# Two cross-attention layers on one core: keys and values of layer 1 projected in eight groups inside the first eight steps of layer 0

## The chip, the core and the metric

The kernel runs on one core of one Trainium2 chip. The core has five engines with instruction streams of their own: TensorE (PE, matmuls into the eight PSUM banks), VectorE (DVE), ScalarE (ACT), GpSimd (POOL) and SyncE (SP), which here only issues DMAs. They wait for each other by semaphores. The metric is the device time of one execution in microseconds; lower is better.

## What is computed

Two layers of the same form, the second on the output of the first. B = 2 batches, 2048 rows, C = 512, context of 128 tokens with 1024 channels, 16 heads of 64:

```python
q = x @ Wq                       # (2, 2048, 512) @ (512, 1024)
k = ctx @ Wk                     # (2, 128, 1024) @ (1024, 1024)
v = ctx @ Wv
logits = einsum('bhqd,bhkd->bhqk', q, k) * 64 ** -0.5 + col_bias   # bias on the columns of a few tokens
probs = softmax(logits, axis=-1)
out = einsum('bhqk,bhkd->bhqd', probs, v)
x = out @ Wo + bo + x
```

Keys and values depend on the context alone, so those of layer 1 can be computed at any time before layer 1 begins.

## The kernel before

**Precision.** Most operands are split in two parts, `hi` (a cast to fp32r by ScalarE) and `lo` (what is left of it, a subtraction by VectorE). A product is then three matmuls: hi x hi, lo x hi, hi x lo.

**Prologue.** The list `TILES` gives the order of 36 weight tiles of 128 x 1024 (512 KB each): layer 0's keys (8 tiles) and values (8), layer 1's keys and values, and four tiles of `Wq0` in between. `w_load(n)` (L243 to 249) loads tile n into one of four stage buffers (halves of `res` and of `o_f`) once tile n-4 is split. ScalarE casts it (L643), VectorE subtracts (L824), TensorE multiplies (L562 for keys, 24 matmuls of 256 columns a tile; L572 for values, 12 of 512 columns). Projected keys and values go to DRAM (`kh_d`, `kl_d`, `v_d`) and `load_k`, `load_v` fetch them for a batch: `load_k` is nine DMAs for half the heads. Among the last tiles stand `project_q(0)`, `project_q(1)` and `logits_a(0)`.

**Steps.** The main part is 138 steps. Step k belongs to a pair of heads of a chunk of 512 rows; a chunk is 8 steps, a layer 64. What each engine does in step k, in program order, written by hand:

- TensorE: `logits_a(k+1)` (L473), `logits_b(k)` (L486), `probs_v(k-1)` (L506), every fourth step `denominators` (L515), half of `project_out(k-10)` (L524), `turn_maxima(k+1)` (L496, a transposition of block maxima), the other half, `project_q(k+3)` (L455, 12 matmuls of 512 columns). The output projection `project_out(u)` exists from u = 0 on, so from step 10.
- VectorE: `block_max(k+1)` (L804), `q_lo(k+2)` (L796), `full_max(k+1)` (L812), `normalise(k-6)` (L876), every fourth step `reciprocals` (L883), `slice_low` (L902) and `add_out(k-10)`.
- ScalarE: `q_hi(k+2)`, the exponentials, a copy of the output, `halves(k)` (two copies for GpSimd), `o_high(k-6)`, `slice_high`. In steps with k % 8 = 5 both split the next chunk of x (L632, L789).
- GpSimd: `folds(k)` (L956), which needs `halves(k)` and is needed by `denominators`, and `o_low(k-6)`.
- SyncE: `dup_q(k+2)` (two DMAs), the spread of a reciprocal, `max_row(k+1)` (L372, waits for `full_max(k+1)`), then `load_slice`, loads of x and of the residual.

`slice_high` and `slice_low` split the output weights of layer 0, eight slices, in steps 2 to 9 (`SPLIT_AT`). The query projections before step 12 alternate between banks 0 and 1 (`q_bank`); from then on bank 1 belongs to the output projection.

Of the kernel before, what the change touches and what calls it, by code (L numbers as in the profile page):

```python
# [12 lines left out]
P = 128  # L13
# [4 lines left out]
def two_cross_attentions(nc, xT, ctxT, masks, Wk, Wv, Wq0, Wq1, Wo, bo, idx, yT):  # L18
# [3 lines left out]
    INNER = Wk.shape[2]  # L22
# [33 lines left out]
    with ExitStack() as ctx:  # L56
# [47 lines left out]
        v_s = [bc[:, :, :], fold[:, 2:4, :]]  # L104
# [10 lines left out]
        m_hi, m_lo = (wo_hi[0:MR, 1, 0, i, :] for i in range(2))  # L115
# [12 lines left out]
        w_used = sem("w_used")  # L128
        k_hi_done = sem("k_hi_done")
# [51 lines left out]
        KV = LAYERS * W_TILES  # L181
        K_STORES = 8

        TILES = []
# [12 lines left out]
        SPLIT_AT = [n + 2 for n in range(8)] + [L1 - 10 + n for n in range(8)] + [L1 + 3 + n for n in range(8)]  # L197
# [20 lines left out]

        ALT = UNIT + AHEAD - 1

        def q_bank(k):
            return out_ps if k % 2 and k < ALT else q_ps

# [18 lines left out]
        def _(sp):  # L242
            def w_load(n):  # L243

                need(sp, w_lo_done, n - 3)
                l, w = TILES[n]
                kk = w % KTL
                src = Wq0[w * P:(w + 1) * P, :] if l is None else (Wk if w < KTL else Wv)[l, kk * P:(kk + 1) * P, :]
                sp.dma_start(stage[n % 4], src).then_inc(w_in[n % 4], 16)
# [23 lines left out]
            def load_k(c, half):  # L273
# [4 lines left out]
                sp.wait_ge(k_out, 16 * K_STORES * (l + 1))  # L278
# [11 lines left out]
            def load_v(c, half):  # L290
                need(sp, pv_done, PAIRS * (c - 1) + 4 * half + 4)
                sp.wait_ge(v_out, 16 * B * (c // NCH + 1))
                cs = slice(half * 512, (half + 1) * 512)
                sp.dma_start(v[:, cs], v_d[c // CPB, :, cs]).then_inc(v_in[half], 16)

            def load_res(c, t):
# [3 lines left out]
                else:  # L300
                    sp.wait_ge(w_lo_done, len(TILES))
# [11 lines left out]
            def load_slice(n):  # L313

                if n < WBUF:
                    sp.wait_ge(k_out, 16 * K_STORES * LAYERS)
# [3 lines left out]
            for n in range(4, len(TILES)):  # L320
                w_load(n)
                l, w = TILES[n]
                if n == 20:
# [11 lines left out]
                if l is not None and w in (W_TILES - 2, W_TILES - 1):  # L335

                    part, dst, split = (k_hi, kh_d, k_hi_done) if w == W_TILES - 2 else (k_lo, kl_d, k_lo_done)
                    for m in range(4):
                        sp.wait_ge(split, 4 * l + m + 1)
                        sp.dma_start(dst[l, :, 2 * m:2 * m + 2, :, :].rearrange("p m b t -> p (m b t)"), part[m])\  # L340
                          .then_inc(k_out, 16)
                if l == 1 and w == 3:

                    sp.wait_ge(ext_out, 16 * LAYERS)
                    sp.wait_ge(pool_c, POOL_CONSTS)
                    load_k(0, 0)
                if l == 1 and w == 6:

                    load_v(0, 0)
                    sp.wait_ge(sup_out, 16 * 4)  # L350
                    for buf in range(2):
                        load_sup(0, buf)
                if l == 1 and w == 9:
                    load_k(0, 1)
                if l == 1 and w == 11:
                    load_v(0, 1)
# [18 lines left out]
            def spread(k):  # L375
# [3 lines left out]
                if k < 2:  # L379
                    sp.wait_ge(v_out, 16 * B * LAYERS)  # L380
# [8 lines left out]
            dup_q(0)  # L389
            dup_q(1)  # L390
            max_row(0)
            for k in STEPS:
# [41 lines left out]
        def _(pe):  # L434
            def project_q(k):
# [3 lines left out]
                if k < 2:  # L439
                    pe.wait_ge(k_lo_done, 4 * LAYERS)  # L440
# [4 lines left out]
                before = k - 2 if k <= ALT else k - 1  # L445
# [13 lines left out]
            def logits_a(k):  # L459
# [9 lines left out]
                if k == 1:  # L469
                    pe.wait_ge(v_done, 4 * LAYERS)  # L470
# [27 lines left out]
            def probs_v(k):  # L498
                c, i = k // PAIRS, k % PAIRS
                if c % CPB == 0 and i % 4 == 0:  # L500
                    pe.wait_ge(v_in[i // 4], 16 * (c // CPB + 1))
# [27 lines left out]
            def before_out(u):  # L529
# [3 lines left out]
                if u == 0:  # L533
                    pe.wait_ge(qhi_done, 2 * ALT)
                    pe.wait_ge(qlo_done, 2 * ALT)
# [12 lines left out]
            for l in range(LAYERS):  # L548
                for w in range(W_TILES):
                    n, kk, sl = l * W_TILES + w, w % KTL, w % 4  # L550
                    if not l and w < KTL and w % 2 == 0:
                        pe.wait_ge(c_lo_done, w // 2 + 1)

                    pe.wait_ge(w_lo_done, TILES.index((l, w)) + 1)
                    parts = ((s_hi[sl], c_hi), (s_lo[sl], c_hi), (s_hi[sl], c_lo))
                    if w < KTL:
                        if w == 0 and l:

                            pe.wait_ge(k_lo_done, 4 * l)
                        for m in range(PAIRS):  # L560
                            for i, (wt, cx) in enumerate(parts):
                                mm = pe.matmul(banks[m // 2][:, (m % 2) * BT:(m % 2 + 1) * BT],  # L562
                                               wt[:, m * P:(m + 1) * P], cx[:, kk, :],
                                               start=(kk == 0 and i == 0 and m % 2 == 0),
                                               stop=(kk == KTL - 1 and i == 2), skip_group_check=True)
                    else:
                        if w == KTL and l:
                            pe.wait_ge(v_done, 4 * l)
                        for b in range(B):
                            for nh in range(2):  # L570
                                for i, (wt, cx) in enumerate(parts):
                                    mm = pe.matmul(banks[4 + 2 * b + nh][:, :], cx[:, kk, b * T:(b + 1) * T],  # L572
                                                   wt[:, nh * 512:(nh + 1) * 512],
                                                   start=(kk == 0 and i == 0), stop=(kk == KTL - 1 and i == 2))
                    mm.then_inc(w_used, 1)
                    if l == 1 and w == KTL + 3:
                        project_q(0)
                    if l == 1 and w == KTL + 4:
                        project_q(1)
                    if l == 1 and w == KTL + 5:  # L580
                        pe.wait_ge(consts, DVE_CONSTS)
                        pe.wait_ge(pool_c, POOL_CONSTS)
                        logits_a(0)
                    if l == 1 and w == KTL + 6:
                        turn_maxima(0)
            project_q(2)

            for k in STEPS:
# [21 lines left out]
        def _(act):  # L610
# [23 lines left out]
            for n, (l, w) in enumerate(TILES):  # L634
# [5 lines left out]
                if l is not None:  # L640

                    need(act, w_used, l * W_TILES + w - 3)
# [3 lines left out]
                if l == 1 and w == 6:  # L646
# [357 lines left out]
```

## Time and profile before

| | us |
|---|---|
| median of 3 runs (1160.9 to 1164.2) | 1162.06 |
| the profiled execution, its time | 1166.67 |
| the same execution, span from first to last instruction | 1164.9 |
| TensorE busy | 1126.1 |
| step 0 begins at | about 124 |

Times in the rows below are of the profiled execution, counted from its first instruction. In the list of waits, "A <- B: n us" is the idle time of A that the end of B ended. In the chain of waits, a row is a start, a duration and what ran; "x12" is the number of instructions merged. In timelines, a row is a start, a duration, the engine and the operation, output <- input, with the idle time before it in brackets. Engine "SPq" is SyncE's issuing of DMAs.

### The profile page before, as it was taken

Reading aid. Unit: us, or ns where it says so; the run is one execution under the profiler, and the core shown is the slowest. Engines: PE = TensorE matmul, PEld = TensorE weight load, DVE = VectorE, ACT = ScalarE, POOL = GpSimd, SP = SyncE. Lnnn points to the kernel's source line nnn. Section 1 sums busy time; section 2 is a strip of 40 time slices with the busy share of each in tenths; the row PEclk is TensorE's granted clock in tenths of the full one; section 3 lists DMA queues with packets and bytes.
Section 4 is the critical chain, followed back from the end, with each engine's and each line's share of the span. In section 5 each row is a group of like instructions: output and inputs, shape, how many; then the busy total and the mean of one; then the engine's idle time right before and its main releaser. Section 6 shows DMA issues by size and latency. Waiting matters only on the chain.

```text
span 1164.9 us, 16953 instructions
## 1 busy us (share of the span) xinstructions
PE 1126.1 (97%) x5056; PEld 784.0 (67%) x5056; DVE 793.4 (68%) x1098; ACT 680.6 (58%) x1166; POOL 560.7 (48%) x400
## 2 busy tenths in 40 slices
PE   6988989999999999999999999999999999999988
PEld 6886645766666666676666666667666666666657
DVE  7654587677676666767776776777676767667764
ACT  4443686656565566656665665656665656656551
POOL 2000355645545464555555466555454554655552
PEclk9998999999999999999999999999999999999999
DMA  7995455363555546364655655353546455453633
GB/s 254 310 273 170 139 126 133 78 153 77 150 140 132 136 98 155 68 168 98 187 142 145 169 129 145 82 156 84 148 121 176 104 121 127 98 146 79 159 74 100
DMA packets 94761, 161.66 MB, mean 139 GB/s; under 512 B 18512, under 2 KB 34000, under 8 KB 94672
## 3 DMA queue, kind: packets, MB, share of 16 engines
q1 hardware_dynamic: 93696, 158.42, 53.1%
q10 hardware_dynamic: 912, 2.12, 0.5%
q8 instruction: 43, 0.70, 0.2%
q14 instruction: 46, 0.38, 0.1%
q0 software_dynamic: 64, 0.03, 0.0%
HBM read 69.75 MB, written 23.13 MB: 80 GB/s over the span
## 4 chain that ended last, share of the span: by engine, by line
PE 89%; DMA 4%; DVE 2%; issue 2%; SPq 1%; ACT 1%; POOL 1%; DVEq 0%; ACTq 0%; POOLq 0%
PE bank L524 31%; PE bank L455 29%; PE bank L506 10%; PE bank L473 5%; PE bank L486 5%; PE bank L515 3%; PE bank L572 3%; PE bank L562 3%; DMA o_f<-Wk 2%; PE bank L496 1%; DMA qa<-qa 1%; SPq L287 1%; DMA v_d<-fold 1%; DVE o_lo L824 0%; DMA res<-Wk 0%
## 5 line engine op out<-in xcount | busy, mean ns | idle before, releaser
L956 POOL TENSOR_TENSOR fold<-fold,probs 64x512 f32<-64x512 f32 x256 | 380.9, 1488 | 535.5 <-ACT fold L694 517.1
L625 ACT CAST qa<-bank 64x512 fp32r<-64x512 f32 x256 | 148.7, 581 | 209.6 <-PE bank L455 206.5
L804 DVE TRANSPOSE_TENSOR_REDUCE mred<-bank 128x16 f32<-128x512 f32 x256 | 167.7, 693 | 145.5 <-PE bank L473 144.9
L524 PE MATMUL bank<-o_hi,wo_hi 128*128 128x512 f32 x512 | 224.0, 438 | 2.3 <-DVE res L891 1.8
L524 PE MATMUL bank<-o_lo,wo_hi 128*128 128x512 f32 x512 | 201.4, 393 | 0.0
L524 PE MATMUL bank<-o_hi,wo_lo 128*128 128x512 f32 x512 | 200.4, 391 | 0.0
L963 POOL TENSOR_TENSOR o_lo<-o_f,o_hi 128x512 fp32r<-128x512 f32 x128 | 170.6, 1333 | 27.9 <-ACT o_hi L708 10.6
L524 PEld LDWEIGHTS bank<-o_hi,wo_hi 128*128 128x128 f32 x512 | 96.1, 188 | 128.1 <-issue 74.6
L796 DVE TENSOR_TENSOR qb<-bank,qa 64x512 fp32r<-64x512 f32 x256 | 171.4, 669 | 14.2 <-ACT qa L625 9.9
L708 ACT CAST o_hi<-o_f 128x512 fp32r<-128x512 f32 x128 | 79.5, 621 | 155.8 <-DVE o_f L876 155.4
L694 ACT COPY fold<-probs 64x512 f32<-64x512 f32 x256 | 158.5, 619 | 10.5 <-PE bank L515 5.0
L455 PE MATMUL bank<-x_hi,wq_hi 128*128 128x512 f32 x512 | 141.1, 396 | 5.2 <-issue 5.1
L683 ACT ACTIVATE probs<-bank 128x512 f32<-128x512 f32 x256 | 138.9, 595 | 10.7 <-PE bank L486 7.3
L506 PE MATMUL bank<-probs,v 128*64 128x512 f32 x512 | 139.0, 621 | 0.0
L455 PE MATMUL bank<-x_lo,wq_hi 128*128 128x512 f32 x512 | 138.5, 392 | 0.1
L455 PE MATMUL bank<-x_hi,wq_lo 128*128 128x512 f32 x512 | 138.5, 393 | 0.0
L876 DVE TENSOR_TENSOR o_f<-o_f,bc 128x512 f32<-128x512 f32 x126 | 130.7, 1037 | 0.5 <-DMA bc<-rec 0.5
L883 DVE RECIPROCAL rec<-bank 128x512 f32<-128x512 f32 x32 | 107.4, 3357 | 22.2 <-DMA bc<-rec 21.6
L455 PEld LDWEIGHTS bank<-x_hi,wq_hi 128*128 128x128 f32 x512 | 95.9, 189 | 27.3 <-issue 5.7
L455 PEld LDWEIGHTS bank<-x_hi,wq_lo 128*128 128x128 f32 x512 | 97.1, 190 | 21.2
L455 PEld LDWEIGHTS bank<-x_lo,wq_hi 128*128 128x128 f32 x512 | 97.1, 190 | 21.0 <-DVE x_lo L789 0.6
L524 PEld LDWEIGHTS bank<-o_lo,wo_hi 128*128 128x128 f32 x512 | 96.1, 188 | 22.5
(86 smaller groups left out, 1200.2 us busy)
## 6 DMA issues: line engine op xcount, KB each, us to landing
bc<-rec SPq DMA_DIRECT2D x126, 256.0 KB, 3.6
qa<-qa SPq DMA_DIRECT2D x128, 128.0 KB, 2.2
qb<-qa SPq DMA_DIRECT2D x128, 128.0 KB, 2.3
x_f<-x_d SPq DMA_DIRECT2D x36, 256.0 KB, 3.2
x_f<-xT SPq DMA_DIRECT2D x32, 256.0 KB, 3.3
res<-xT SPq DMA_DIRECT2D x32, 256.0 KB, 3.6
x_d<-res SPq DMA_DIRECT2D x32, 256.0 KB, 3.4
res<-x_d SPq DMA_DIRECT2D x28, 256.0 KB, 3.4
```

The costliest lines, as they stand in the source:

```text
L455: mm = pe.matmul(q_bank(k)[:, :], wt[:, i, t, :], xx[:, t, :], start=(n == 0), stop=(n == 3 * XT - 1))
L506: mm = pe.matmul(pv_ps[h * D:(h + 1) * D, :], v[:, hd * D:(hd + 1) * D], probs[:, k % 2, h, :], start=True, stop=True)
L524: mm = pe.matmul(out_bank(u)[:, :], wt[:, hf, t, kk, :], oo[:, 4 * hf + kk, :], start=(kk == 0 and n == 0), stop=(kk == 3 and n == 2))
L625: nc.scalar.copy(qa[0:D, buf, h, :], q_bank(k)[h * D:(h + 1) * D, :]).then_inc(qhi_done, 1)
L683: nc.scalar.activation(probs[:, k % 2, h, :], lg_ps[k % 2][h][:, :], ACT.Exp).then_inc(p_done, 1)
L694: nc.scalar.copy(fold[h * D:(h + 1) * D, k % 4, :], probs[(1 - h) * D:(2 - h) * D, k % 2, h, :])\
L796: nc.vector.tensor_tensor(qb[0:D, buf, h, :], q_bank(k)[h * D:(h + 1) * D, :], qa[0:D, buf, h, :], ALU.subtract).then_inc(qlo_done, 1)
L804: nc.vector.tensor_reduce(mred[:, buf, 16 * h:16 * h + 16], lg_ps[buf][h][:, :].rearrange("p (b q) -> p b q", q=32), AX_X, ALU.max, apply_ ...
L876: nc.vector.tensor_tensor(o_f[:, k % OBUF, :], o_f[:, k % OBUF, :], by, ALU.mult).then_inc(on_done, 1)
L883: nc.vector.reciprocal(rec[:, :], sum_ps[:, :]).then_inc(rec_done, 1)
L956: nc.gpsimd.tensor_tensor(fold[at, k % 4, :], fold[at, k % 4, :], probs[at, k % 2, h, :], ALU.add).then_inc(fold_done, 1)
L963: nc.gpsimd.tensor_tensor(o_lo[:, i, :], o_f[:, k % OBUF, :], o_hi[:, i, :], ALU.subtract).then_inc(o_done, 1)
```

## The change

The prologue loads 20 tiles: layer 0's keys and values and `Wq0`. Layer 1's keys and values become eight groups of 256 output columns (four of keys, four of values), group g in step g. A group is one load of 128 x 2048 (1 MB) into the whole of `res`, which has no second buffer; one cast by ScalarE and one subtraction by VectorE into one of two pairs of buffers; 48 matmuls of 256 columns on TensorE into bank 1, half of them ahead of `turn_maxima(k+1)` and half behind it; then `group_keep`, which takes the bank's contents to `w_st`, and a store to DRAM. Bank 1 is therefore no longer available for queries (except for k = 1). The eight splits of the output weights move to steps 8 to 15. Values of batch 0 of layer 0 stay in SBUF instead of going through DRAM. `load_k` of both halves stands around `dup_q(0)`, behind the stores of the keys. The arrays `Wk`, `Wv` are given as one array per layer, layer 1's in tiles.

```diff
         TILES = []
-        for n in range(KV):
-            TILES.append((n // W_TILES, n % W_TILES))
-            if n in (9, 13, 17, 21):
-                TILES.append((None, (n - 9) // 4))
+        for w in range(W_TILES):
+            TILES.append((0, w))
+            if w in (3, 5, 7, 9):
+                TILES.append((None, (w - 3) // 2))
...
-        SPLIT_AT = [n + 2 for n in range(8)] + [L1 - 10 + n for n in range(8)] + [L1 + 3 + n for n in range(8)]
+        SPLIT_AT = [n + 8 for n in range(8)] + [L1 - 10 + n for n in range(8)] + [L1 + 3 + n for n in range(8)]
...
         def q_bank(k):
-            return out_ps if k % 2 and k < ALT else q_ps
+            return out_ps if k == 1 else q_ps
...
+            def load_group(g):
+
+                if g == 0:
+                    sp.wait_ge(w_lo_done, AT[W_TILES - 3] + 1)
+                need(sp, g_lo_done, g)
+                sp.dma_start(g_f, (Wk1 if g < 4 else Wv1)[g % 4, :, :, :].rearrange("p k n -> p (k n)")).then_inc(g_in, 16)
...
+            load_group(0)
+            load_k(0, 0)
+            for buf in range(2):
+                load_sup(0, buf)
...
             dup_q(0)
+            load_k(0, 1)
             dup_q(1)
             max_row(0)
...
                 if ok(k + 1):
                     max_row(k + 1)
                 c, s = k // PAIRS, k % PAIRS
+                if k + 1 < GROUPS:
+                    load_group(k + 1)
+                if 0 < k <= GROUPS:
+                    store_group(k - 1)
...
+            def project_group(g, kks):
+                hi, lo = g_hi[g % 2], g_lo[g % 2]
+                pe.wait_ge(g_lo_done, g + 1)
+                if g == 0:
+                    pe.wait_ge(qhi_done, 4)
+                    pe.wait_ge(qlo_done, 4)
+                need(pe, g_kept, g)
+                for kk in kks:
+                    for half in range(2):
...
+                if k < GROUPS:
+                    project_group(k, range(0, 4))
                 if u >= 0:
                     before_out(u)
                     project_out(u, (0, 1))
                 if ok(k + 1):
                     turn_maxima(k + 1)
+                if k < GROUPS:
+                    project_group(k, range(4, 8))
...
                 if ok(k - 1):
                     copy_o(k - 1)
+                if k + 1 < GROUPS:
+                    group_high(k + 1)
                 if ok(k):
                     halves(k)
                 if ok(k - NORM):
                     o_high(k - NORM)
+                if k < GROUPS:
+                    group_keep(k)
...
+            def group_low(g):
+                dve.wait_ge(g_hi_done, g + 1)
+                nc.vector.tensor_tensor(g_lo[g % 2], g_f, g_hi[g % 2], ALU.subtract).then_inc(g_lo_done, 1)
...
+                if k + 1 < GROUPS:
+                    group_low(k + 1)
                 if ok(k - NORM):
                     normalise(k - NORM)
                 if k > 0 and k <= LAST and k % 4 == 0:
                     reciprocals(k // 4 - 1)
+                if k < GROUPS:
+                    group_keep(k)
```

SyncE, one of the steps 1 to 3. `qa<-qa` and `qb<-qa` are `dup_q(k+2)`, `qb<-mrow` is `max_row(k+1)`. Before:

```order
L363 DMA qa<-qa 32x1024
L365 DMA qb<-qa 32x1024
L372 DMA qb<-mrow 1x32x32
L318 DMA w_st<-Wo 128x512
L264 DMA x_f<-xT 128x512
```

After, step 2 (`res<-Wk1` is `load_group(3)`, and the rows behind it are `store_group(1)`):

```order
L396 DMA qa<-qa 32x1024
L398 DMA qb<-qa 32x1024
L405 DMA qb<-mrow 1x32x32
L369 DMA res<-Wk1 128x2048
L375 DMA kh_d<-w_st 128x512
L375 DMA kl_d<-w_st 128x512
L278 DMA x_f<-xT 128x512
```

The load of the next group stands behind the row maximum of the same step, and the load of a slice of the output weights is gone.

VectorE, step 4. `mred` is `block_max`, `qb` is `q_lo`, `mrow` is `full_max`, `rec` the reciprocals. Before:

```order
L804 TENSOR_REDUCE mred<-bank 128x16 x2
L796 TENSOR_TENSOR qb<-bank,qa 64x512 x2
L812 TENSOR_REDUCE mrow<-bank 32x32
L883 RECIPROCAL rec<-bank 128x512
L902 TENSOR_TENSOR wo_lo<-w_st,wo_hi 128x512
```

After (the last row is `group_keep(4)`):

```order
L872 TENSOR_REDUCE mred<-bank 128x16 x2
L864 TENSOR_TENSOR qb<-bank,qa 64x512 x2
L880 TENSOR_REDUCE mrow<-bank 32x32
L921 TENSOR_TENSOR o_lo<-res,o_hi 128x2048
L962 RECIPROCAL rec<-bank 128x512
L934 COPY w_st<-bank 128x512
```

The subtraction of the next group's weights stands ahead of the copy that frees the bank of this group, and in this step the reciprocal stands between them.

ScalarE, step 3. `qa` is `q_hi`, `probs` the exponentials, `fold` is `halves`. Before:

```order
L625 CAST qa<-bank 64x512 x2
L683 ACTIVATE probs<-bank 128x512 x2
L701 COPY o_f<-bank 128x512
L694 COPY fold<-probs 64x512 x2
L718 CAST wo_hi<-w_st 128x512
```

After:

```order
L680 CAST qa<-bank 64x512 x2
L747 ACTIVATE probs<-bank 128x512 x2
L765 COPY o_f<-bank 128x512
L717 CAST wo_hi<-res 128x2048
L758 COPY fold<-probs 64x512 x2
L726 ACTIVATE w_st<-bank 128x512
```

The cast of the next group's weights, which waits for their load, now stands ahead of the copies that GpSimd's folds need.

## Rows read from the trace of the kernel before

**Rows 1.** The page, busy time of each engine.
```profile
PE 1126.1 (97%) x5056; PEld 784.0 (67%) x5056; DVE 793.4 (68%) x1098; ACT 680.6 (58%) x1166; POOL 560.7 (48%) x400
```

**Rows 2.** Windows: busy PE, PEld, DVE, ACT, POOL, then granted clock, DMA share, GB/s.
```profile
43.00:58.00 15.00, 15.00 (x74) 12.70 (x73) 6.85 (x6) 5.26 (x5) 0.00 (x0) 1.00 1.03 357
...
73.00:86.00 13.00, 9.30 (x65) 9.10 (x64) 7.30 (x8) 5.49 (x8) 0.00 (x0) 0.87 0.99 260
...
97.00:102.00 5.00, 0.00 (x0) 0.00 (x0) 2.45 (x2) 1.28 (x2) 0.00 (x0) 0.77 0.77 292
```

**Rows 3.** Waits from 30 to 125 us.
```profile
ACT o_hi L643 <- DMA o_f<-Wk: 13.7, 6, 4.0
```

**Rows 4.** The chain of waits, step 2 as far as its query projection, then step 8's begin.
```profile
134.21 0.45 PE bank L473 x2
...
135.11 1.01 PE bank L506 x4
136.12 0.27 PE bank L496
136.39 2.82 PE bank L455 x12
...
168.99 0.45 PE bank L473 x2
```

**Rows 5.** Timeline of VectorE: `full_max(1)` in step 0 and `full_max(8)` in step 7.
```profile
126.99 0.28 DVE L812 TENSOR_REDUCE mrow<-bank 32x32 fp32r<-32x128 f32 x1
...
167.06 0.28 DVE L812 TENSOR_REDUCE mrow<-bank 32x32 fp32r<-32x128 f32 x1
```

**Rows 6.** Timeline of TensorE, last keys matmul and first values matmul of layer 0.
```profile
34.44 0.28 PE L562 MATMUL bank<-wo_lo,o_hi 128*128 128x256 f32 x1
34.56 0.40 PE L572 MATMUL bank<-o_hi,wo_hi 128*128 128x512 f32 x1
```

**Rows 7.** The chain of waits: TensorE's pieces behind idle gaps, and one without.
```profile
81.41 4.50 PE bank L562 x24
...
102.08 5.08 PE bank L455 x12
...
112.60 2.72 PE bank L572 x12
...
180.75 4.40 PE bank L455 x12
```

**Rows 8.** Timeline of ScalarE: two casts of weight tiles.
```profile
92.07 2.02 ACT L643 CAST o_hi<-res 128x1024 fp32r<-128x1024 f32 x2
```

**Rows 9.** Timeline of VectorE: key parts, weight tiles, a reciprocal, the split of x.
```profile
38.91 0.68 DVE L863 SCALAR_TENSOR_TENSOR probs<-bank,o_f 128x512 fp32r<-128x512 f32 x1
...
52.73 2.49 DVE L824 TENSOR_TENSOR o_lo<-o_f,o_hi 128x1024 fp32r<-128x1024 f32 x2 [3.45 <-ACT o_hi L643]
...
147.58 3.33 DVE L883 RECIPROCAL rec<-bank 128x512 f32<-128x512 f32 x1
...
154.22 2.48 DVE L789 TENSOR_TENSOR x_lo<-x_f,x_hi 128x512 fp32r<-128x512 f32 x4
```

**Rows 10.** Timeline of SyncE in step 0: the DMA issued right behind `max_row(1)`.
```profile
127.86 0.58 SPq L318 DMA_DIRECT2D w_st<-Wo  x1
```

**Rows 11.** DMA issues (size each, us to landing); first, GB/s from 121 to 127 us.
```profile
GB/s 0 0 0 0 0 0 0 0 0 0 0 0 0 0 0 0 0 410 410 437 410 382 382 437 410 410 410 437 410 410 328 382 437 410 82 0 0 218 218 300
...
v_d<-fold ACTq DMA_DIRECT2D x1, 512.0 KB, 3.6
...
w_st<-Wo SPq DMA_DIRECT2D x7, 256.0 KB, 2.9
...
o_f<-Wk SPq DMA_DIRECT2D x10, 512.0 KB, 6.9
```

**Rows 12.** Timeline of GpSimd: the folds of steps 4 and 5.
```profile
147.88 2.71 POOL L956 TENSOR_TENSOR fold<-fold,probs 64x512 f32<-64x512 f32 x2 [2.06 <-ACT fold L694]
...
155.67 3.85 POOL L956 TENSOR_TENSOR fold<-fold,probs 64x512 f32<-64x512 f32 x2 [5.08 <-ACT fold L694]
```

More of the change, by code:

```diff
@@ L103, in two_cross_attentions @@
         k_lo = [probs[:, m // 2, m % 2, :] for m in range(4)]
-        v_s = [bc[:, :, :], fold[:, 2:4, :]]
+        v_s = fold[:, 2:4, :]
         tok = rec
@@ L334, in _ @@
                                          part[a * MR // 2:(a + 1) * MR // 2, :].bitcast(F32)).then_inc(sup_out, 16)
[L335 to L356, printed above, removed]
+            for part, to, split in ((k_hi, kh_d, k_hi_done), (k_lo, kl_d, k_lo_done)):
+                for m in range(4):
+                    sp.wait_ge(split, m + 1)
+                    sp.dma_start(to[0, :, 2 * m:2 * m + 2, :, :].rearrange("p m b t -> p (m b t)"), part[m])\
+                      .then_inc(k_out, 16)
@@ L546, in before_out @@
                     pe.wait_ge(res_done, u - 5)
[L548 to L560, printed above, removed]
-                            for i, (wt, cx) in enumerate(parts):
[L562 to L585, printed above, removed]
@@ new lines, in _ @@
+            for w in range(W_TILES):
+                kk, sl = w % KTL, w % 4
+                if w < KTL and w % 2 == 0:
+                    pe.wait_ge(c_lo_done, w // 2 + 1)
+                pe.wait_ge(w_lo_done, AT[w] + 1)
+                parts = ((s_hi[sl], c_hi), (s_lo[sl], c_hi), (s_hi[sl], c_lo))
+                if w < KTL:
+                    for m in range(PAIRS):
+                        for i, (wt, cx) in enumerate(parts):
+                            mm = pe.matmul(banks[m // 2][:, (m % 2) * BT:(m % 2 + 1) * BT],
+                                           wt[:, m * P:(m + 1) * P], cx[:, kk, :],
+                                           start=(kk == 0 and i == 0 and m % 2 == 0),
+                                           stop=(kk == KTL - 1 and i == 2), skip_group_check=True)
+                else:
+                    for b in range(B):
+                        for nh in range(2):
+                            for i, (wt, cx) in enumerate(parts):
+                                mm = pe.matmul(banks[4 + 2 * b + nh][:, :], cx[:, kk, b * T:(b + 1) * T],
+                                               wt[:, nh * 512:(nh + 1) * 512],
+                                               start=(kk == 0 and i == 0), stop=(kk == KTL - 1 and i == 2))
+                mm.then_inc(w_used, 1)
+                if w == KTL + 3:
+                    project_q(0)
+                if w == KTL + 4:
+                    project_q(1)
+                if w == KTL + 5:
+                    pe.wait_ge(consts, DVE_CONSTS)
+                    pe.wait_ge(pool_c, POOL_CONSTS)
+                    logits_a(0)
+                if w == KTL + 6:
+                    turn_maxima(0)
@@ new lines, in group_keep @@
+            def group_keep(g):
+                if g < 4:
+                    act.wait_ge(g_used, g + 1)
+                    if g == 0:
+                        act.wait_ge(k_out, 16 * K_STORES)
+                    need(act, k1_out, 32 * g)
+                    nc.scalar.mul(g_out[0].bitcast(F32R), out_ps[:, :], SCALE).then_inc(k1_hi_done, 1)
+            q_hi(0)
+            q_hi(1)
+            group_high(0)
+            act.wait_ge(w_used, W_TILES)
+            act.wait_ge(consts, DVE_CONSTS)
@@ L865, in _, with group_keep @@
                           .then_inc(k_lo_done, 1)
+            def group_low(g):
+                dve.wait_ge(g_hi_done, g + 1)
+                nc.vector.tensor_tensor(g_lo[g % 2], g_f, g_hi[g % 2], ALU.subtract).then_inc(g_lo_done, 1)
+            def group_keep(g):
+                if g < 4:
+                    dve.wait_ge(k1_hi_done, g + 1)
+                    nc.vector.scalar_tensor_tensor(out=g_out[1].bitcast(F32R), in0=out_ps[:, :], scalar=SCALE,
+                                                   in1=g_out[0].bitcast(F32R), op0=ALU.mult, op1=ALU.subtract)\
+                      .then_inc(g_kept, 1)
+                else:
+                    dve.wait_ge(g_used, g + 1)
+                    if g == 4:
+                        dve.wait_ge(k_out, 16 * K_STORES)
+                    need(dve, v1_out, 16 * (g - 4))
+                    nc.vector.tensor_copy(g_out[2], out_ps[:, :]).then_inc(g_kept, 1)
+            q_lo(0)
+            q_lo(1)
+            block_max(0)
+            full_max(0)
+            group_low(0)
+            dve.wait_ge(w_used, W_TILES)
+            dve.wait_ge(sup_out, 16 * 4)
+            for nh in range(2):
+                nc.vector.tensor_copy(v[:, nh * 512:(nh + 1) * 512], banks[4 + nh][:, :]).then_inc(v_done, 1)
             assert chain[0] == DVE_CONSTS, chain[0]
```

156 lines of the change are left out of this document (92 added, 64 removed).

## The prediction

> **What bounds the kernel now.** I read the page first: TensorE is busy for 97% of the span, so a gain has to come from stretches in which it has little to do or waits [rows 1]. The stretches of the table by windows show two such places. From 43 to 107 us, where the keys and values of layer 1 are projected, the DMA engines are full or nearly so (shares of 1.03, 0.99 and 0.77) and TensorE loses time: 3.7 us between 73 and 86, and all 5.0 us from 97 to 102 [rows 2]. The list of waits says for what: ScalarE stood idle ahead of its casts 13.7 us for the largest group of weight loads alone [rows 3]. The second place is steps 0 to 9 of layer 0, which have no output projection. There the chain of waits is TensorE alone for steps 1 to 3, in a row of 0.45 + 0.45 + 1.01 + 0.27 + 2.82 = 5.0 us a step [rows 4], and later it gains pieces of VectorE. The change takes work out of the first place and puts it into the second.
>
> I measure both kernels at one mark, the end of the row maximum `full_max(k+1)` in step k; I call it F(k). Before, F(0) is 126.99 + 0.28 = 127.3 us and F(7) is 167.06 + 0.28 = 167.3 us [rows 5]: seven steps in 40.0 us.
>
> **Part 1: the shorter prologue.** Layer 0's keys end at 34.6 us with TensorE never waiting in between; matmuls of 256 columns start 0.12 us apart, so 24 of them, a keys tile, are 2.88 us, and 12 of 512 columns, a values tile or a query projection, take 2.72 us [rows 6, 7]. The changed kernel loads only 20 tiles instead of 36 before step 0, so I expect TensorE and not the DMA to set its pace: four values tiles, 4 x 2.72 = 10.9, bring it to 45.5 us. There `project_q(0)` waits until all tiles are split, and the last one can be cast only once twelve are used: half of the 2.02 us that two casts take and half of the 2.49 of two subtractions, with 0.1 between the engines, are 2.4, so 47.9 us [rows 8, 9]. Then three query projections and four values tiles, 7 x 2.72 = 19.1; the first logits and transposition, 0.45 + 0.27; then step 0 as far as its mark: logits 0.45 + 0.45, half a group 2.88 + 0.1, transposition 0.27, maximum 0.05 + 0.28. That is 47.9 + 19.1 + 0.7 + 4.5 = 72.2, and 0.4 for some slow matmuls after the wait of 2.4 us: F(0) = 72.6 us, 54.7 us earlier. Of the loads of layer 0's keys, the nine DMAs of each half cost SyncE about 9 x 0.58 = 5.2 us [rows 10]; they now stand directly ahead of the first duplications of queries. By my timeline they fit under the values tiles; if they don't, it costs up to 5 us.
>
> **Part 2: eight groups in steps 0 to 7.** A group is 48 matmuls of 256 columns, 48 x 0.12 = 5.76 us, eight of them 46.1 us. If only that counted, a step would be 5.0 + 5.76 = 10.8 us of TensorE. But a group needs 1 MB of weights in the one buffer `res`, cast by ScalarE, subtracted by VectorE, and SyncE issues the load of group k+1 behind `max_row(k+1)`. That waits for `full_max(k+1)`, which waits for `turn_maxima(k+1)`, which TensorE runs only after the first half of group k. So there is a loop from one mark to the next, with nothing in it that can run ahead:
> - SyncE issues the row maximum, then the load: the second DMA behind the mark was issued at 127.86, so 127.86 - 127.27 = 0.59 us [rows 5, 10].
> - The 1 MB load. No row shows one. From below: 1 MB written in two pieces was there 3.6 us after the second issue, some 4.0 after the first; from above: 0.5 MB with other tiles in flight took 6.9 us [rows 11]. A 256 KB load takes 2.9, and 0.79 MB more at the 410 GB/s or so of those two writes 1.9: 4.8, and with a little for the traffic beside it I take 4.9; the queue is nearly empty at that point (the stores of the group before are issued behind it).
> - Cast of 2048 columns: two of 1024 in a row took 2.02 us; in one instruction a start less, 1.93, and 0.05 to hand over [rows 8].
> - Subtraction of 2048 columns: two of 1024 took 2.49; in one instruction 2.31, and 0.05 [rows 9].
> - `group_keep(k)` on VectorE stands behind that subtraction and frees the bank for group k+1: 0.68 + 0.05 [rows 9]. ScalarE's part of it, behind two copies of `halves`, is about done by then.
> - The first half of group k+1, 2.88 + 0.1, transposition 0.27, maximum 0.05 + 0.28.
>
> The sum is 0.59 + 4.9 + 1.98 + 2.36 + 0.73 + 2.98 + 0.6 = 14.1 us, 3.4 us above the 10.8 us of work, so TensorE stands idle 3.4 us in every step ahead of its group. Seven loops are 98.7 us.
>
> Three things stand in the loop once each. In step 4 `denominators(0)` waits for the fold of step 3 on GpSimd. That follows ScalarE's copies, which now stand behind a cast that waited for the load; and GpSimd and VectorE held each other up (a pair of folds took 3.85 us instead of 2.7 while VectorE ran its four x subtractions) [rows 9, 12]. The folds then end 2 x 1.3 us after the subtraction, and with 1.0 us for the denominators themselves the group starts 3.0 us later; if GpSimd isn't held up it is 1.2. In the same step the reciprocal, 3.33 us, stands between VectorE's subtraction and `group_keep(4)` [rows 9]. In step 6 a normalisation, 0.7, stands there too. Together 7.0 us. The splits of x in step 5 (2.5 us on VectorE [rows 9], about as much on ScalarE) run while the load is under way and cost nothing.
>
> **The clock.** Before, TensorE ran slower after each long gap: 24 matmuls took 4.50 us instead of 2.88 after 3.7 us idle, a query projection 5.08 instead of 2.72 after 5.1 us, and another 4.40 instead of 2.8 after 3.6 us; the granted clock was 0.87 in the stretch with the first of them and 0.77 in the gap of 5 us itself [rows 2, 7]. Those gaps cost 1.6 to 2.4 us each. Gaps of 3.4 us lie just under the three that cost something, and what falls behind the first half of a group is absorbed by the stall that follows. I take 1.2 us a step out of 0 to 1.6: 7 x 1.2 = 8.4 us.
>
> The Trainium skill (TensorE: Matmul & The Clock Gate, "HAM oscillation — how this bites in real kernels") describes a kernel in which each tile of work waits on a DMA and so starts at half the clock every time. The trace agrees after its long gaps; by that rule the first half of every group would run at half the clock, and the result would be that of rival (c).
>
> **The sum.** F(7) = 72.6 + 98.7 + 7.0 + 8.4 = 186.7 us against 167.3: 19.4 us later. From the mark to the start of step 8 there is now half a group and a query projection, 2.88 + 2.82 - 0.33 = 5.4 us, against 168.99 - 167.34 = 1.65 before [rows 4, 5]: 3.7 us. The splits of the output weights move from steps 2 to 9 into steps 8 to 15, where one instruction of about 0.7 us more on ScalarE and on VectorE [rows 9] stands beside some 7.7 us of TensorE (5.0 and the 12 matmuls of the output projection); query projections before step 12 lose their second bank. I take 1 us for both, 0 to 3. All in all +24.1 us. The profiled execution, span 1164.9 and time 1166.7, lies 0.4% above the median of 1162.1; added to the median the forecast is **1186 us**.
>
> The Trainium skill (DMA: Bandwidth & Descriptors, "Measured (HBM→SBUF, 128 partitions, SWDGE, issued from GpSimd)") has 6.15 us for 1 MB. That was another issuing path; my rows put some 410 GB/s beside it. With it in place of 4.9 the sum would be 7 x 1.25 = 9 us higher, 1195 us.
>
> **The rivals.** (a) *The load is hidden.* If weights are always there in time, TensorE sets the pace: F(7) = 72.6 + 7 x 10.8 + 1 = 149.2, 18.1 us earlier than before, and with 3.7 + 1 the result is 1162 - 13.4 = 1149 us, faster. For it speaks that ScalarE and VectorE have room (busy for 58% and 68% of the span [rows 1]), and that 1 MB a step of 10.8 us is far below what the DMA engines can move. Against it speaks the order on SyncE: the load can't be issued before its own step's maximum. It decides from the point at which the seven steps average under 12.9 us, extras included, where I have 114.1/7 = 16.3. A faster load alone can't do that: even at 4.0 us and without any slow clock they average 14.2. (b) *The clock stays up.* Gaps of 3.4 us may be too short: 8.4 us less, 1178 us. (c) *Every first half runs at half the clock*: 256 columns at 1.2 GHz take 0.213 us, so 24 x (0.213 - 0.12) = 2.2 us a step, 7 x (2.2 - 1.2) = 7 more than I take, 1193 us. (d) *The prologue stays with the DMA.* Four query tiles now come among layer 0's keys and values, and key loads stand ahead of the duplications; if TensorE waits there as it did from 73 to 102 us before, that is 5 to 10 us more, 1194 us.
>
> **How the numbers follow.** Forecast 0.63; (a) 0.05; something between (a) and the forecast, where the loop is much shorter than I think, 0.05; (b) 0.13; (c) 0.07; (d) 0.07. A measurement of this kernel can tell about 0.3% (3.5 us) from no change. Faster 0.07, same 0.04, slower 0.89. For the range: the load between 4.0 and 6.2 us gives -6 to +9, the clock -8 to +7, GpSimd -2; with (b), (c) and (d) inside and (a) left out, 1168 to 1203 us.
>
> **What would show it.** Right: the first maximum of step 0 ends near 73 us; loads of 1 MB are issued about 0.6 us behind each maximum and land about 5 us later; TensorE stands idle 3 to 4 us ahead of each group; the marks lie 14 to 16 us apart, that of step 4 to 5 farther; F(7) near 187 us; from step 10 on nothing changes. Wrong: marks 11 us apart (then (a)), a granted clock of 1 in all steps (b), or F(0) beyond 78 us (d).

## The result, and the profile after

The changed kernel takes 1205.39 us (median of 4 runs, 1202.89 to 1208.1) against 1163.05 us (median of 4): ratio 1.037, 95% interval 1.033 to 1.040. It is slower by 42 us, where 24 were forecast; the time lies just beyond the range (1168 to 1203). In the experiments below, one of e3's four runs (1446 us at a granted clock of 0.75) and one of e8's six (3874 us) were slow ones and are left out, and e3b repeats e3 because the trace of e3 is that of its slow run.

Busy time, and the granted clock in 40 slices, of the changed kernel's page (the first line answers to [rows 1]):

```profile
PE 1133.7 (94%) x5152; PEld 797.5 (66%) x5152; DVE 793.9 (66%) x1092; ACT 677.6 (56%) x1156; POOL 570.8 (48%) x400
...
PEclk9998788899999999999999999999999999999999
```

TensorE is busy 8 us longer in a span that is 36 us longer. The digits below 9 stand in the fourth to the eighth slice (90 to 240 us); the groups run from 71 to 203 us. The marks F(k), the ends of `full_max(k+1)`, read from VectorE's timeline of the profiled executions:

| us | F(0) | F(1) | F(2) | F(3) | F(4) | F(5) | F(6) | F(7) | F(8) | F(10) | F(15) |
|---|---|---|---|---|---|---|---|---|---|---|---|
| before | 127.3 | 132.5 | 137.5 | 142.5 | 147.7 | 154.3 | 161.2 | 167.3 | 173.4 | 189.2 | 228.8 |
| changed | 74.5 | 90.3 | 107.6 | 124.7 | 146.0 | 166.0 | 182.2 | 200.2 | 208.9 | 227.9 | 268.6 |
| difference | -52.7 | -42.2 | -29.9 | -17.8 | -1.7 | +11.7 | +21.0 | +32.9 | +35.6 | +38.7 | +39.8 |

From F(15) on the difference stays between 37 and 40 us, and at the last mark it is 36.2. The prologue gives 52.7 us, seven steps take 85.6 back, and the stretch from F(7) to F(15) takes 7 more.

The two profiled executions are 36.2 us apart, the medians 42.3. Before's profiled execution took 1166.67 us, 3.6 above its median, and the changed kernel's 1202.89, 2.5 below its own. Where the 3.6 come from can be seen in e8 and e11 below, which have the prologue of the kernel before unchanged: their F(0) is 123.4 and 122.9 us, not 127.3. Their chains of waits, first e8, then e11, have the piece that starts at 81.41 us in [rows 7] some 4 us earlier:

```profile
77.84 4.64 PE bank L562 x24
...
77.14 4.63 PE bank L562 x24
```

So the profile of before that the forecast was worked from has a prologue of some 4 us more than those two, and the gain of 52.7 us at F(0) is probably that much too large for a usual execution.

The chain of waits of the changed kernel over one loop and the begin of the next, steps 0 to 1 (start, duration, what ran):

```profile
74.25 0.29 DVE mrow L880
...
74.56 0.53 SPq L405
...
75.14 5.14 DMA res<-Wk
...
80.30 1.91 ACT o_hi L717
...
82.23 1.94 DVE o_lo L921
...
84.44 0.70 DVE w_st L926
...
85.27 4.59 PE bank L597 x24
89.87 0.12 PE bank L532
...
90.01 0.29 DVE mrow L880
...
90.32 0.53 SPq L405
...
90.89 6.22 DMA res<-Wk
```

It is the loop of the forecast, piece for piece: row maximum, load, cast, subtraction, `group_keep`, half a group, transposition, row maximum. What stands beside it is the size: the load takes 5.1 us once and then 6.2, and 24 matmuls take 4.6 us. In the next loop they take 5.06 us, and in the seven first halves of the groups behind a wait the granted clock is 0.56 to 0.67 on average. The DMA issues of steps 0 to 7 (size, median us to landing):

```profile
res<-Wv SPq DMA_DIRECT2D x4, 1024.0 KB, 5.8
res<-Wk SPq DMA_DIRECT2D x3, 1024.0 KB, 6.1
```

The chain of waits in steps 3 to 5 has two of the three extras. In step 3 the copies of `halves` and the folds come behind the cast that waited for the load, and the denominators behind them; in step 5 TensorE's group begins behind step 4's reciprocal (which ends at 160.06 us) and `group_keep`:

```profile
125.31 7.08 DMA res<-Wv
132.41 1.33 ACT wo_hi L717
...
134.33 0.62 ACT fold L758
135.03 2.74 POOL fold L1039
137.90 1.27 POOL fold L1039
139.21 1.94 PE bank L551 x8
141.15 4.39 PE bank L600 x24
...
160.06 0.64 DVE w_st L934
160.84 4.74 PE bank L600 x24
```

### The profile page after: what moved, and what is told of

Its sections match the earlier page's. It is cut to its first block, busy times and chain, and to the rows that moved or that the text cites. A ratio compares the mean times of both kernels' runs of the same rounds, so it can differ in the third digit from the quotient of the medians.

```text
span 1201.1 us, 17128 instructions
## 1 busy us (share of the span) xinstructions
PE 1133.7 (94%) x5152; PEld 797.5 (66%) x5152; DVE 793.9 (66%) x1092; ACT 677.6 (56%) x1156; POOL 570.8 (48%) x400
## 4 chain that ended last, share of the span: by engine, by line
PE 84%; DMA 6%; DVE 3%; issue 3%; SPq 2%; ACT 2%; POOL 1%; DVEq 0%; ACTq 0%; POOLq 0%
PE bank L560 31%; PE bank L491 27%; PE bank L542 9%; PE bank L509 5%; PE bank L522 4%; PE bank L551 3%; DMA res<-Wk 2%; DMA res<-Wv 2%; PE bank L600 2%; PE bank L597 1%; PE bank L623 1%; PE bank L532 1%; SPq L304 1%; DMA qa<-qa 1%; ACT o_hi L717 1%
## 5 line engine op out<-in xcount | busy, mean ns | idle before, releaser
L1039 POOL TENSOR_TENSOR fold<-fold,probs 64x512 f32<-64x512 f32 x256 | 389.7, 1522 | 556.2 <-ACT fold L758 537.9
L1046 POOL TENSOR_TENSOR o_lo<-o_f,o_hi 128x512 fp32r<-128x512 f32 x128 | 171.9, 1343 | 30.8 <-ACT o_hi L772 13.6
L772 ACT CAST o_hi<-o_f 128x512 fp32r<-128x512 f32 x128 | 79.5, 621 | 161.6 <-DVE o_f L955 161.2
L962 DVE RECIPROCAL rec<-bank 128x512 f32<-128x512 f32 x32 | 107.4, 3358 | 24.0 <-DMA bc<-rec 23.4
L880 DVE TENSOR_REDUCE mrow<-bank 32x32 fp32r<-32x128 f32 x128 | 35.7, 279 | 116.8 <-PE bank L532 115.6
```

Source lines behind the costliest of these rows:

```text
L962: nc.vector.reciprocal(rec[:, :], sum_ps[:, :]).then_inc(rec_done, 1)
L1039: nc.gpsimd.tensor_tensor(fold[at, k % 4, :], fold[at, k % 4, :], probs[at, k % 2, h, :], ALU.add).then_inc(fold_done, 1)
L1046: nc.gpsimd.tensor_tensor(o_lo[:, i, :], o_f[:, k % OBUF, :], o_hi[:, i, :], ALU.subtract).then_inc(o_done, 1)
```

## The experiments

Times are medians; each has its own runs of the kernel before beside it, whose medians lie between 1161.4 and 1163.9 us, so differences of less than 2 or 3 us between kernels that were measured apart say little. Where a gain over the changed kernel is given, it is the difference of the medians. The theory is the loop: a step is as long as the way from a row maximum through the load and back. The rivals: one group a step is too much for the load, for ScalarE and VectorE or for TensorE, wherever the load is issued; or the loss is in the clock alone.

**e1, the load issued early.** The changed kernel with one call moved.

```diff
             for k in STEPS:
+                if k + 1 < GROUPS:
+                    load_group(k + 1)
                 if ok(k + 2):
                     dup_q(k + 2)
...
                     max_row(k + 1)
                 c, s = k // PAIRS, k % PAIRS
-                if k + 1 < GROUPS:
-                    load_group(k + 1)
```

> Only the place of the load changes: load_group(k+1) is issued at the head of step k, as soon as group_low(k) has freed the buffer, instead of behind max_row(k+1). Theory 1 (a loop through the row maximum): the load is issued some 6 us earlier in each step and the marks F(k) lie 11 to 12 us apart instead of 17.9; F(7) comes near 160 us instead of 200, and the time is about 1165 us, as before the change. Rival (the load itself, or ScalarE and VectorE, are too slow for one group a step, wherever it is issued): marks stay 16 us apart or more and the time stays over 1190 us. What can remain of the loop: load 6.0 + cast 1.9 + subtraction 2.3 = 10.3 us, just under TensorE's 10.8.

Measured: 1156.42 us, 49 us less than the changed kernel (47 by the differences to before), and faster than before: ratio 0.995, interval 0.993 to 0.997. The marks lie 10.71 us apart, with 11.69 where the denominators are; F(7) is 151.3. The chain of waits of a step holds nothing but TensorE:

```profile
85.89 2.75 PE bank L597 x23
88.64 2.75 PE bank L491 x12
91.39 0.45 PE bank L509 x2
91.84 0.45 PE bank L522 x2
92.29 1.01 PE bank L542 x4
93.30 3.07 PE bank L597 x24
96.37 0.11 PE bank L532
```

And the stretches F(0) to F(7) as one window each (busy PE, PEld, DVE, ACT, POOL, granted clock, DMA share, GB/s). Of the changed kernel:

```profile
74.53:200.19 125.66, 88.52 (x494) 74.33 (x493) 46.87 (x56) 46.73 (x67) 31.20 (x17) 0.82 0.38 111
```

Of e1:

```profile
75.38:151.32 75.94, 75.94 (x494) 62.90 (x493) 47.36 (x56) 45.78 (x67) 32.48 (x16) 1.00 0.56 169
```

The same number of matmuls and nearly the same work on the other engines: 125.7 us in one place of the load, 75.9 in the other. The loads take as long in e1 (medians 6.5 and 6.1 us), but nobody waits. That settles it between the loop and the rival that a group a step is too much: e1 changes nothing but the place of the load in SyncE's order.

**e2, the stores out of the load's way.** `store_group(k - 1)` moved ahead of `max_row(k + 1)`:

```diff
+                if 0 < k <= GROUPS:
+                    store_group(k - 1)
                 if ok(k + 1):
                     max_row(k + 1)
...
-                if 0 < k <= GROUPS:
-                    store_group(k - 1)
```

> The stores of group k-1 are issued ahead of max_row(k+1), so they are done when the load of group k+1 begins; everything else as in the changed kernel. If the stores beside the load are why it takes 6.1 us in steps 1 to 4 and 5.1 in step 0 (where there is no store), those loads fall back to about 5.1 to 5.3 us and the time falls by 4 to 6 us. If the difference has another cause, loads stay at 6 us and the time stays within 2 us.

Measured: 1198.64 us, 7 less. The DMA issues of step 2:

```profile
res<-Wk SPq DMA_DIRECT2D x1, 1024.0 KB, 5.1
kh_d<-w_st SPq DMA_DIRECT2D x1, 256.0 KB, 2.9
kl_d<-w_st SPq DMA_DIRECT2D x1, 256.0 KB, 4.0
```

Six of the seven loads take 4.9 to 5.1 us now, the one of step 3 takes 5.6. In the changed kernel the stores were issued behind the load, half a us and more, and still lengthened it: the forecast had taken them for harmless because they come later. The changed kernel's own loads say the same. With no store behind it the load took 5.1 us, though a 256 KB load of x was issued 0.6 us behind it; with one store, in steps 5 and 6, 5.6; with two 6.1 to 6.2, and in step 3 7.1, where its issue alone took 1.28 us instead of 0.58.

The marks of e2's profile moved less than its loads: F(0) to F(7) is 123.0 us instead of 125.7. The seven loads together are 36.0 us instead of 41.8, 5.8 less, but the seven first halves are 36.0 instead of 33.1, 2.9 more. The first of them is

```profile
85.59 5.46 PE bank L597 x24
```

at a granted clock of 0.50, behind a wait of 3.5 us, where the changed kernel has 4.59 us at 0.63 behind a wait of 3.5 us too. So the loads gave nearly 6 us, and the clock took half of it back in this execution.

**e6, half the load.** The changed kernel with the load of a group cut to 512 KB:

```diff
-                sp.dma_start(g_f, (Wk1 if g < 4 else Wv1)[g % 4, :, :, :].rearrange("p k n -> p (k n)")).then_inc(g_in, 16)
+                sp.dma_start(g_f[:, 0:1024], (Wk1 if g < 4 else Wv1)[g % 4, :, 0:4, :].rearrange("p k n -> p (k n)")).then_inc(g_in, 16)
```

> The changed kernel with loads of a group cut to its first 512 KB (the other half of the buffer keeps what it had, so half of the keys' and values' sum for layer 1 is wrong); cast, subtraction and matmuls as before. Where the load stands in the loop, its landing time goes straight into the marks: 0.5 MB less at about 400 GB/s is 1.3 us less, loads from 6.1 to about 4.8 us, seven loops 9 us, time about 1196. If the loop were set by something beside the load, the marks wouldn't move.

Measured: 1190.59 us, 15 less. The loads land after 4.2 (keys) and 4.4 us (values), 1.4 to 1.9 less, and F(0) to F(7) takes 110.0 us instead of 125.7: 2.2 us a step. Of these 15.6 us in all, the seven loads are 11.2 (30.6 instead of 41.8) and the seven first halves the other 4.5 (28.6 instead of 33.1). So the landing time goes into the step in full, and the clock gives something on top. It does not follow the length of the gap, though: the first half behind 2.3 us of idle time took 4.60 us, those behind 2.6 and 3.5 us took 3.11. The keys and values of layer 1 are not right in this kernel, as half of their weights are missing.

**e3 and e3b, matmuls in the gaps.** 14 matmuls nobody reads ahead of groups 1, 2, 3, 6 and 7, and 28 ahead of the denominators of step 4 (in steps 6 and 7 they wait for a reciprocal first, so that they fall into the gap):

```diff
+            def keep_warm(n):
+                for _ in range(n):
+                    pe.matmul(sum_ps[:, :], c_hi[:, 0, 0:P], c_hi[:, 0:2, :].rearrange("p a n -> p (a n)"),
+                              start=True, stop=True)
```

> Adds matmuls whose result nobody reads (14 of 512 columns, 3.2 us, ahead of groups 1, 2, 3, 6 and 7, and 28 ahead of the denominators of step 4) where TensorE stands idle, so the gap ahead of the group is under 2 us. If the slow clock behind each gap is what lengthens a first half from 2.9 to 4.6 to 5.1 us, the first halves of those groups take 2.9 us at a granted clock of 1, and the time falls by 6 x 1.8 = 11 us, to about 1194. If the first half is longer for another reason (bank, weights), it stays at 4.7 us and the time doesn't fall, or rises.

> The same kernel as e3, for a second look at its profile. With matmuls in the gaps the first halves of groups 1, 2, 3, 6 and 7 should take 2.9 us at a granted clock of 1 and the marks F(1) to F(3) and F(6) to F(7) lie 1.7 to 2.0 us closer together than in the changed kernel; the time near 1196 us again.

Measured: 1195.28 and 1194.35 us, 10 to 11 less. In the chain of waits of e3b two first halves with the filled gaps, and that of group 5, whose gap was left empty, are:

```profile
86.52 3.10 PE bank L602 x24
...
100.99 3.10 PE bank L602 x24
...
152.79 5.18 PE bank L605 x24
```

The first two were 4.59 and 5.06 us, group 5's was 4.74. The five halves behind filled gaps ran at a granted clock of 1.00, group 5's at 0.54, and F(0) to F(7) takes 113.8 us. So the length of a first half is the clock and not the bank or the weights, and it costs 1.5 to 2 us a gap. It also shows that the clock is the smaller share: with it mended in all loops but one the groups still cost 38 us more than in e1.

**e4, the order on ScalarE and VectorE.** In the changed kernel `halves(k)` moved ahead of `group_high(k + 1)`, and on VectorE `group_keep(k)` ahead of `normalise` and `reciprocals`.

> ScalarE runs halves(k) ahead of the cast that waits for the load, and VectorE runs group_keep ahead of the normalisation and the reciprocals. The forecast's three extras in the loop (denominators waiting for folds in step 4, the reciprocal in step 4, the normalisation in step 6) should go: F(3) to F(4) from 21.2 to about 17, F(4) to F(5) from 20.0 to about 17, F(6) to F(7) from 18.0 to 16.5; 8 to 9 us less, about 1197. If they are hidden anyway, the marks don't move.

Measured: 1201.74 us, 4 less. F(3) to F(4) fell from 21.2 to 17.3, F(4) to F(5) from 20.0 to 17.4 and F(6) to F(7) from 18.0 to 16.3, 8.2 us together and as expected; but F(0) to F(1), F(1) to F(2) and F(5) to F(6) rose by 0.9, 0.5 and 0.8. The extras are real. The other three loops rose by their loads and first halves, which this edit doesn't touch: the first half of the first was 5.46 us instead of 4.59, in the second load and first half were 0.2 us longer each, and the load of the third took 6.25 us instead of 5.56.

**e5, e1 and e4 together.**

> The early load of e1 together with the order of e4. With the load early, marks were 10.71 us apart, which is TensorE's own work, but 11.7 from F(3) to F(4) (that step has the denominators, 1.0 us of TensorE). Theory: nothing is left in the loop, so the order gains nothing more: F(7) at 151 us again and the time within 2 us of e1's 1156. Rival: ScalarE's cast ahead of halves still delays folds; then e5 is 2 to 4 us faster than e1.

Measured: 1157.46 us, e1 again (F(7) at 151.3 in both). Outside the loop the same order costs nothing.

**e7, groups cut to a token.** In the changed kernel load, cast and subtraction of 256 columns, 6 matmuls a group; the keys and values of layer 1 are left out.

> The groups of steps 0 to 7 are cut to a token: a load, a cast and a subtraction of 256 columns and 6 matmuls instead of 48, so the keys and values of layer 1 are not computed. Everything else is as in the changed kernel, the place of the load too. It shows part 1 of the forecast (a shorter prologue, 52.7 us at the mark F(0)) without part 2. If the loop of the changed kernel matters through its length, the loop here is 0.6 + 3 + 0.3 + 0.4 + 0.7 + 0.8 + 0.6 = 6.4 us a step, and F(7) is near 74.5 + 45 = 120 us, the time near 1125. If the loop didn't exist, steps would take 5.0 + 0.7 = 5.7 us, F(7) near 115 and the time near 1120.

Measured: 1143.71 us, not 1125. Three marks in a row, F(1) to F(3), lie 9.17 us apart, where TensorE has 5.7 us of work. Its chain of waits:

```profile
93.22 0.52 SPq L405
...
93.78 2.65 DMA res<-Wk
...
96.89 0.62 ACT fold L758
...
97.53 0.62 ACT fold L758
...
98.20 0.61 ACT w_st L726
...
99.44 0.50 DVE mred L872
...
101.34 0.69 DVE qb L864
...
102.07 0.29 DVE mrow L880
```

My 6.4 us was a miss: with a short load the loop closes on another path, from the cast through `halves`, ScalarE's and VectorE's `group_keep`, then the block maxima and query subtractions that VectorE has ahead of the next row maximum. A step is 3.5 us longer than TensorE's work even when the load brings almost nothing. How much of that is the place of the load isn't shown, as no run has token groups with the load early, and the single query bank alone makes a step 1.0 us longer in e11 below.

**e8 and e11, the two side edits on the kernel before.** Both take one query bank from k = 2 on; e8 also splits the output weights in steps 8 to 15.

```diff
         def q_bank(k):
-            return out_ps if k % 2 and k < ALT else q_ps
+            return out_ps if k == 1 else q_ps
...
-                before = k - 2 if k <= ALT else k - 1
+                before = k - 1 if k > 2 else k - 2
```

> The kernel before, with only two parts of the change: the eight splits of layer 0's output weights in steps 8 to 15 instead of 2 to 9, and query projections in one bank from k = 2 on. The forecast gave both together 1 us, 0 to 3; in the changed kernel and in e1 the stretch from F(7) to F(14) is 61.2 us against 53.75 before, of which 3.7 are the half group and query projection behind F(7). If the two parts cost the other 3 to 4 us, this kernel is 2 to 4 us slower than before; if those come from the end of the groups instead (stores and slices in SyncE's queue), it is within 1 us.

> The kernel before with the single query bank from k = 2 on and nothing else; with e8 it tells the two parts apart. In e8 the first five steps took 6.1 us instead of 5.1. If the bank does that alone, the marks F(0) to F(4) lie 6.1 apart here too and the time is 4 to 6 us above before; the rest of e8's 7.3 us is then the slices. If e8's loss was the slices, this kernel is within 2 us of before.

Measured: e8 1170.53 us (ratio 1.007, 1.004 to 1.009), e11 1169.98 us (1.005, 1.003 to 1.007). The bank alone costs 6 us in the kernel before, and marks F(0) to F(3) are 6.1 us apart instead of 5.0 to 5.2. The chain of waits of e11:

```profile
127.28 0.64 DVE qb L796
...
127.96 0.70 DVE qb L796
128.66 0.14 issue
128.80 3.00 PE bank L455 x12
```

The query projection waits for the subtraction just before it, which VectorE does behind its block maxima. From F(7) to F(15) before takes 61.5, e11 64.0, e8 65.8 and the changed kernel 68.4 us: 2.5 for the bank, 1.8 for the slices and 2.7 for the rest, nearly all of it from F(7) to F(8) (8.7 us instead of e8's 6.4), where the half group is.

**e9 and e10, a version that beats both.** e9 is e1 with `project_q(0)`, `project_q(1)`, `logits_a(0)` and `turn_maxima(0)` each one values tile later. e10 adds:

```diff
         def q_bank(k):
-            return out_ps if k == 1 else q_ps
+            return out_ps if k in (1, 11) else q_ps
...
-                before = k - 1 if k > 2 else k - 2
+                before = k - 1 if k > 2 and k not in (11, 12) else k - 2
+                if k == 11:
+                    pe.wait_ge(g_kept, GROUPS)
...
+                if k == 8:
+                    spread(k - NORM + 1)
                 if ok(k + 2):
                     dup_q(k + 2)
```

> e1 with project_q(0), project_q(1), logits_a(0) and turn_maxima(0) each one values tile later. In the changed kernel and in e1 TensorE waits 4.0 us for the last tile's split ahead of project_q(0), and then runs it in 4.5 instead of 2.7 us. If that wait is only the order, it is covered by the tile put ahead of it: F(0) about 4 to 5 us earlier than e1's 75.4, the time about 1152. If SyncE's key loads and duplications are what sets the begin of step 0, F(0) stays at 75.

> e9 with two more edits behind the groups: query projection 11 gets the second bank again (so 11 and 12 need not wait for the subtraction just before them), and in step 8 the spread of a reciprocal is issued ahead of dup_q. From F(7) to F(10) e1 takes 27.65 us where the kernel before takes 21.84. If the single bank and the late spread are the cause, that becomes 24 to 26 us and the time 2 to 3 us less than e9's; if it is VectorE's own work (reciprocal, slice, maxima), nothing changes.

In the chain of waits of the changed kernel `project_q(0)` stood behind the last tile's split, and ran slowly:

```profile
44.64 3.96 issue
48.60 4.52 PE bank L491 x12
```

In e9:

```profile
48.33 0.44 issue
48.77 2.96 PE bank L491 x12
```

Measured: e9 1155.31 us, F(0) at 73.3 instead of 75.4, so of the 4 to 5 us expected only 2.1 arrive; behind it the chain now has the duplication DMA of the first queries ahead of their logits (2.7 us), and then VectorE's subtraction for group 0 and its copies of values, from 65.1 to 68.6 us. e10 1150.27 us, ratio 0.989, interval 0.986 to 0.991, 5 less than e9. F(7) to F(10) takes 23.4 us instead of e9's 27.8; how the bank and the earlier spread share that wasn't tried. e10 is 13.6 us faster than the kernel before.

## Why the prediction was right or wrong

- **What bounds the kernel, and the loop:** right. The order on SyncE ties the load to the row maximum; e1 removes just that and 49 us with it. The work of a step without a wait was forecast as 10.8 us, and is 10.71 in e1. Rival (a), 1149 us if the load is hidden, did not come true for this kernel; e1 is that case, at 1156.
- **Part 1:** F(0) is 74.5 us instead of 72.6. The last tile's split came at 48.6 us instead of 47.9, and the slow clock behind that wait cost 1.8 us where I had 0.4. The gain was also reckoned from a profile of before with a prologue some 4 us longer than in e8 and e11.
- **The load, 4.9 us:** this is the term that was mis-sized most. The seven loads took 5.14 + 6.22 + 6.11 + 7.08 + 6.08 + 5.56 + 5.59 = 41.8 us, against 34.3. The first, with no store behind it, was 0.2 from my value. The step that failed is "the stores of the group before are issued behind it", from which I concluded that they don't matter: e2 shows that they do, 5.8 us in the seven loads. The Trainium skill's 6.15 us for 1 MB (DMA: Bandwidth & Descriptors, "Measured (HBM→SBUF, 128 partitions, SWDGE, issued from GpSimd)"), which I had set aside, was nearer to these loads (6.0 on average) than my value, but by luck. The Trainium skill's figure counts only the time in which the DMA engines are busy, and here the whole way from issue to landing of a load without a store behind it was 5.1 us.
- **The clock, 1.2 us a step:** too small as well, and the reason for it did not hold. The seven first halves took 33.1 us, against 20.1 at the 2.87 us of an undisturbed one: 13 us instead of 8.4. I argued from the gap of 3.4 us lying just under those that had cost something. The gaps ahead of the groups were 3.5 to 7.7 us, but the shortest of them, 3.5 us ahead of group 1, already cost 1.7 us in the changed kernel and 2.6 in e2, and in e6 a gap of 2.3 us cost 1.7 while one of 3.5 cost 0.2. Rival (c), 2.2 us a step, was nearer; so was the Trainium skill's rule (TensorE: Matmul & The Clock Gate, "HAM oscillation — how this bites in real kernels"). The trace of the changed kernel agrees with it in all seven loops, though not with the full price (granted clocks of 0.56 to 0.67 in the first halves, 1.9 us a loop), and e3b with the other side of it; in e6 two of the groups that waited for a DMA ran at a granted clock of 1.00.
- **The extras, 7.0 us:** 125.7 - 41.8 - 33.1 less seven times the 6.0 us of the fixed pieces leaves 8.6: 3.8 for folds and denominators (forecast 3.0), 3.2 for the reciprocal (3.33) and 1.7 for the normalisation (0.7). Their kind is right, and e4 removes 8.2 us in those three loops. With the fixed pieces 6.0 instead of 6.3, the loops come to 125.7 us against 114.1.
- **Behind F(7), 3.7 + 1 us:** measured 7.0. The first is 2.7, the second 4.3 where I had given 0 to 3. I had taken the single query bank for nearly free; e11 shows 6 us for it on the kernel before, 2.5 of them behind F(7).

The sum of the misses: 1.9 (prologue), 11.6 (loops), 2.3 (behind F(7)) make (by rounding 0.1 off) the 15.7 us between the 24.1 forecast and the 39.8 at F(15). By the end of the two profiled executions the 39.8 us have become 36.2, and the medians are 42.3 apart because the one profile lies 3.6 us above its median and the other 2.5 below. The range had its upper end, 1203, from the bounds of load and clock together, and both came out high but inside them; nothing in it stood for the bank and the stretch behind F(7), since I had called them nearly free.

## What to carry to other kernels

A prefetch is worth nothing behind a wait on its queue that depends on the present step's work: look at what the issuing engine waits for ahead of the load, follow that wait back, and if it comes to the consumer, the load is a link of a loop and its full length is in every step. Issue it as soon as its buffer is free. And when work is moved into a stretch "with room", price the buffers it takes from its neighbours too: a second PSUM bank whose loss had been priced, with other things, at 1 us was worth 6 us in the kernel before.

## What the runs showed of the hardware

- Two stores of 256 KB issued on the same queue 0.6 and 1.1 us behind a 1 MB load made it land 1 us later (6.2 instead of 5.1 us), and took 6.2 and 6.5 us themselves instead of 2.9 and 4.0. One such store made it 5.6 us; a 256 KB load of x 0.6 us behind it left it at 5.1.
- 1 MB in one DMA landed after 5.1 us with no store behind it, 512 KB after 4.2 to 4.4, 128 KB after 2.7.
- Gaps of 3.5 to 7.7 us on TensorE ahead of a group, or in one step ahead of the denominators before it, were each followed by 24 matmuls in 4.4 to 5.1 us instead of 2.9; 14 matmuls without a use in the gap kept the granted clock at 1.00. The length of a gap alone did not tell its price: behind 3.5 us of idle time the 24 matmuls took 3.11 (e6), 4.59 (changed kernel) and 5.46 us (e2), and behind 2.3 us 4.60 (e6).
